# Four-layer transformer on one core: feed-forward gates by broadcast loads, last norms inside the next attentions, half tiles with gate and up in one stationary tile

## The diff under test

The gates of feed-forwards 2 and 3 are kept as (expert, token tile), transposed once in the attention before, stored to DRAM, and loaded per tile by DMAs that broadcast a row of 512 tokens to the partitions of its expert, into four slots. `side`, `wide` and `blocks` go. The norm of the last group moves from the end of feed-forwards 1 and 2 into the first steps of the rotary and the decay attention. The first weights of those attentions are loaded during the feed-forward before. The half tile of feed-forwards 0 and 3 holds 64 gate and 64 up rows in one stationary tile, so it needs one product where there were two. The diff, cut to its core:

```diff
 # feed_forward
+                def gates_of(n):
+                    g, t = divmod(n, NTL)
+                    if t < ROUTED:
+                        i = gated.index(n)
+                        if i >= 4:
+                            sp.wait_ge(hid_ready, gated[i - 4] + 1)
+                        for e, r0, r1 in spread_rows(t):
+                            sp.dma_start(gate[r0:r1, i % 4], gates[e:e + 1, g * GRP:(g + 1) * GRP].to_broadcast([r1 - r0, GRP])).then_inc(gate_loaded[i % 4], 16)
+                    elif t == ROUTED:
+                        if g >= 2:
+                            sp.wait_ge(hid_ready, (g - 1) * NTL)
+                        sp.dma_start(shared[:, g % 2], gates[shared_row:shared_row + 1, g * GRP:(g + 1) * GRP].to_broadcast([P, GRP])).then_inc(shared_loaded[g % 2], 16)
...
                 for t in range(0 if ternary else NTL):
                     sp.dma_start(ws[:, t], w[t]).then_inc(loaded[t], 16)
                     if raw is not None:
                         sp.dma_start(qs[:, t], raw[0][t]).then_inc(loaded[t], 16)
+                    if spread is not None:
+                        gates_of(t)
+                if spread is not None:
+                    for n in range(NTL, TOTAL):
+                        gates_of(n)
+                        if out is not None and n % NTL == 1 and n > NTL:
+                            store(n // NTL - 1)
+                for dst, src, arrived in ahead:
+                    sp.dma_start(dst, src).then_inc(arrived, 16)
...
-                    for a in range(parts):
+                    for a in range(up_of(t) // D):
                         for kd in range(KD):
                             last = nc.tensor.matmul(pg[:, n % 2, a, :], ...)
-                    if side is not None:
-                        if blocks is not None:
-                            pe.wait_ge(widened, n + 1)
-                        for k in range(NC):
-                            column = weigh(g * NC + k, t) if weigh else wide[:, n % 3, k]
-                            last = nc.tensor.transpose(side[:, n % 2, k * P:(k + 1) * P], column, T.ident[:])
-                        last.then_inc(wide_mm, 1)
...
-                        ch.link(nc.vector.tensor_tensor(h, act1[:, n % 2], side[:, n % 2, :], ALU.mult))
-                        nc.vector.tensor_tensor(h, h, act1[:, n % 2] if kind == "relu2" else pg[:, n % 2, 1, :], ALU.mult).then_inc(hid_ready, 1)
+                        ch.link(nc.vector.tensor_tensor(h, a1, over[lo:], ALU.mult))
+                        nc.vector.tensor_tensor(h, h, u1, ALU.mult).then_inc(hid_ready, 1)
 # rotary attention (decay attention alike, at its steps 1, 3 and 5, transposes and copies at step 7)
+                    if t == 7:
+                        pe.wait_ge(late_xn_ready, 1)
+                        for kd in range(KD):
+                            for j in range(NC):
+                                last = nc.tensor.transpose(ps[:, 1 + 2 * kd, j * P:(j + 1) * P], xn[:, j, kd * P:(kd + 1) * P], T.ident[:])
+                            last.then_inc(late_turned, 1)
...
+                    if s == GATES:
+                        pe.wait_ge(gates_ready, 1)
+                        k = into_cols()
+                        for i in range(2):
+                            last = nc.tensor.transpose(ps[:, k, i * P:(i + 1) * P], T.g2[:, 8 * i:8 * i + 8].rearrange("p e t -> p (e t)"), T.ident[:])
+                        last.then_inc(cols_mm, 1)
...
+                    if t == 0:
+                        late_centre()
+                    if t == 2:
+                        late_variance()
+                    if t == 4:
+                        late_normalise()
 # calls
-    feed_forward(nc, T, "f0", F0, "sigmoid", None, prepare=quantise, ternary=True, norms=NG - 1)
+    feed_forward(nc, T, "f0", F0, "sigmoid", None, prepare=quantise, ternary=True, norms=NG - 1, half=True)
-    feed_forward(nc, T, "f1", 8, "silu", ins["f1w"])
+    feed_forward(nc, T, "f1", 8, "silu", ins["f1w"], norms=NG - 1, ahead=[...])   # eight constants of the rotary attention
-                 prepare=dequantise, raw=(ins["f2q"], ins["gs"]))
+                 prepare=dequantise, raw=(ins["f2q"], ins["gs"]), norms=NG - 1,
+                 ahead=[(T.e_wts[:, i], ins["w3all"][i], T.e_loaded[i]) for i in range(3)])
+    feed_forward(nc, T, "f3", 17, "silu", ins["f3w"], spread=(experts_of, T.gates3, T.gates_stored, E3), out=T.out, half=True)
```

More of the change, by code:

```diff
@@ L1093, in _, with feed_forward @@
                 ch.link(nc.vector.reciprocal(T.ternary[:], T.ternary[:]))
-BLK = 16
-EX, SH = 8 * 176 // BLK, 704 // BLK
-def feed_forward(nc, T, name, NTL, kind, w, weigh=None, blocks=None, prepare=None, raw=None, ternary=False, out=None, norms=NG):
+def feed_forward(nc, T, name, NTL, kind, w, half=False, spread=None, prepare=None, raw=None, ternary=False, out=None, norms=NG, ahead=()):
     parts = 1 if kind == "relu2" else 2
@@ L1103, in feed_forward @@
     TOTAL = NG * NTL
+    HALF = NTL - 1 if half else None
+    up_of = lambda t: D if t == HALF else up_cols
     TURN = min(5, NTL - 1)
@@ L1116, in feed_forward @@
         pg, py = psum("pg", [P, 2, parts, GRP]), psum("py", [P, 2, GRP])
-        side = psum("side", [P, 2, GRP]) if weigh or blocks is not None else None
         flip = psum("flip", [P, 2, GRP]) if out is None else None
-        wide = sb("wide", [P, 3, NC, P]) if blocks is not None else None
+        spread_rows, gates, gates_stored, shared_row = spread if spread is not None else (None,) * 4
+        gate = sb("gate", [P, 4, GRP]) if spread is not None else None
+        shared = sb("shared", [P, 2, GRP]) if shared_row is not None else None
         loaded = [sem(f"loaded{t}") for t in range(NTL)]
@@ L1122, in feed_forward @@
                                                                  sem("summed"), sem("sum_mm"))
-        widened = sem("widened")
+        gate_loaded = [sem(f"gate_loaded{i}") for i in range(4)]
+        shared_loaded = [sem(f"shared_loaded{i}") for i in range(2)]
+        ROUTED = NTL if shared_row is None else max(t for t in range(NTL) if spread_rows(t)[0][0] < shared_row) + 1
+        gated = [n for n in range(TOTAL) if n % NTL < ROUTED]
         up_mm, wide_mm, act_ready, hid_ready, y_part, added = (sem("up_mm"), sem("wide_mm"), sem("act_ready"), sem("hid_ready"),
@@ L1131, in _, with store @@
             def _(sp):
+                def store(g):
+                    sp.wait_ge(added, g + 1)
+                    sp.dma_start(out.rearrange("(t p) d -> p t d", p=P)[:, g * NC:(g + 1) * NC], T.x[:, g * NC:(g + 1) * NC]).then_inc(stored, 16)
+                def gates_of(n):
[10 more added lines that the diff above has]
+                        sp.dma_start(shared[:, g % 2], gates[shared_row:shared_row + 1, g * GRP:(g + 1) * GRP].to_broadcast([P, GRP])).then_inc(shared_loaded[g % 2], 16)
                 if raw is not None:
                     sp.dma_start(gs[:], raw[1]).then_inc(g_loaded, 16)
+                if spread is not None:
+                    sp.wait_ge(gates_stored, 32)
                 for t in range(0 if ternary else NTL):
@@ L1137, in _ @@
                         sp.dma_start(qs[:, t], raw[0][t]).then_inc(loaded[t], 16)
+                    if spread is not None:
+                        gates_of(t)
+                if spread is not None:
+                    for n in range(NTL, TOTAL):
[4 more added lines that the diff above has]
+                    sp.dma_start(dst, src).then_inc(arrived, 16)
                 if out is not None:
-                    for g in range(NG):
-                        sp.wait_ge(added, g + 1)
-                        sp.dma_start(out.rearrange("(t p) d -> p t d", p=P)[:, g * NC:(g + 1) * NC], T.x[:, g * NC:(g + 1) * NC]).then_inc(stored, 16)
+                    store(NG - 1)
                     sp.wait_ge(stored, 16 * NG)
@@ L1151, in down @@
                     for k in range(NC):
[L1152 removed]
+                        last = nc.tensor.matmul(py[:, k // 2, (k % 2) * D:(k % 2 + 1) * D], hid[:, m % 3, k * P:(k + 1) * P], ws[:, t, up_of(t):up_of(t) + D],
                                                 start=(t == 0 and k % 2 == 0), stop=(t == NTL - 1), skip_group_check=True)
@@ L1223, in _ @@
                         act.wait_ge(hid_ready, n - 1)
-                    nc.scalar.activation(act1[:, n % 2], pg[:, n % 2, 0, :], func).then_inc(act_ready, 1)
-                    if blocks is not None and n + 2 < TOTAL:
-                        widen(n + 2)
+                    if t == HALF:
+                        nc.scalar.activation(act1[P // 2:, n % 2], pg[0:P // 2, n % 2, 0, :], func).then_inc(act_ready, 1)
+                    else:
+                        nc.scalar.activation(act1[:, n % 2], pg[:, n % 2, 0, :], func).then_inc(act_ready, 1)
                     if out is None and g and t == 2:
@@ L1290, in _ @@
                         dve.wait_ge(y_part, n - 2)
-                    h = hid[:, n % 3]
```

(144 more changed lines are left out.)

86 lines of the change are left out of this document (59 added, 27 removed).

## The program it belongs to

```python
x = x + L0_attn(xn) + L0_ffn(xn)     # xn = layernorm(x), again before each layer; x is 2048 tokens x 256
...
# feed-forward 0: 704 channels; feed-forward 1: 1024 channels, silu(gate) * up
# feed-forward 2: 16 experts of 128 channels
z  = einsum('th,ehi->tei', x, w_up)
a  = square(maximum(z, 0)) * wdense[:, :, None]      # wdense: weights of the 2 best experts, 0 for the rest
y  = einsum('tei,eih->th', a, w_down)
# feed-forward 3: 8 experts of 176 channels and a shared one of 704
h  = silu(x @ w_gate) * (x @ w_up)                   # per expert
routed = einsum('eth,te->th', h @ w_down, combine)
out = routed + sigmoid(x @ shared_gate_w)[:, None] * (silu(x @ sw_gate) * (x @ sw_up)) @ sw_down
```

## The kernel as it stood

| | us |
|---|---|
| median of 3 runs | 5377.7 (5375.22 to 5377.79) |
| profiled execution, its own time | 5368.24 |
| span of the profile | 5366.5 |
| TensorE busy | 5157.1 (96%) |
| VectorE busy | 3250.6 (61%) |
| ScalarE busy | 2770.8 (52%) |
| mean granted TensorE clock | 0.984 of full speed |

### One profiled run, no edit

One profiled execution on the slowest core, in us unless ns is written; L12 is line 12 of the kernel. 1 busy time (PEld: TensorE's weight loads), 2 busy tenths in 40 slices (PEclk: granted clock), 3 DMA queues, 4 the chain that ended last, 5 costly groups with the idle time before them and its releaser, 6 DMA issues. The chain is left out here.

```text
span 5366.5 us, 139231 instructions
## 1 busy us (share of the span) xinstructions
PE 5157.1 (96%) x58978; PEld 3445.3 (64%) x58978; DVE 3250.6 (61%) x7451; ACT 2770.8 (52%) x6000; POOL 1899.5 (35%) x2353
## 2 busy tenths in 40 slices
PE   6999999999999989999999998999998999999999
PEld 3666666666666665777777654333566677677565
DVE  6999999999999963444444326766444444444222
ACT  5888888888787841555555413666312222222111
POOL 4888888888888840000000002000000111111000
PEclk9999999999999989999999997999999999999999
DMA  1000000000000000000000000000101211121100
GB/s 32 7 8 12 8 8 8 8 7 8 12 8 25 3 2 12 11 13 11 15 13 9 28 0 9 1 1 1 63 1 49 70 63 63 69 70 63 54 5 8
DMA packets 34220, 114.65 MB, mean 21 GB/s; under 512 B 4417, under 2 KB 9793, under 8 KB 33601
## 3 DMA queue, kind: packets, MB, share of 16 engines
q1 hardware_dynamic: 33600, 105.74, 5.8%
HBM read 103.63 MB, written 2.10 MB: 20 GB/s over the span
## 5 line engine op out<-in xcount | busy, mean ns | idle before, releaser
L719 POOL TENSOR_TENSOR d_kq<-d_kq,d_tot 128x512 f32<-128x512 f32 x448 | 526.6, 1176 | 91.0 <-PE d_lpd L323 63.5
L825 DVE SCALAR_TENSOR_TENSOR d_qkv<-d_fr,d_wts,d_qkv 128x509 f32<-128x509 f32 (+2 forms) x576 | 427.1, 742 | 35.2 <-ACT d_qkv L663 16.1
L2042 DVE TENSOR_REDUCE r_nm<-r_ps 128x2 f32<-128x1024 f32 x256 | 312.5, 1224 | 142.8 <-PE r_ps L1870 141.8
L1240 POOL TENSOR_TENSOR f1rstd<-f1var,mhalf 128x4 f32<-128x4 f32 x4 | 4.0, 1009 | 1090.7 <-DVE f1var L1265 1090.7
L312 PE MATMUL d_fr<-xnT,d_wts 128*128 128x512 f32 x768 | 371.9, 608 | 12.6 <-DVE d_qkv L825 7.3
L2139 PE MATMUL e_pj<-xnT,e_wts 128*128 128x512 f32 x768 | 348.0, 603 | 12.2 <-DMA e_wts<-in_w3all 10.3
L1973 ACT ACTIVATE r_pT<-r_ps 128x512 f32<-128x512 f32 x512 | 276.7, 596 | 145.8 <-PE r_ps L1835 145.3
L723 POOL TENSOR_TENSOR d_kF<-d_kF,d_tot 128x256 f32<-128x256 f32 x448 | 306.2, 684 | 113.4 <-PE d_lpd L323 108.5
L1573 DVE TENSOR_TENSOR c_sc<-c_sc,c_mask 128x128 f32<-128x128 f32 x256 | 76.6, 299 | 383.1 <-PE c_sc L1425 383.1
L1470 PEld LDWEIGHTS c_po<-c_pT,c_vt 128*128 128x128 f32 x2304 | 294.7, 191 | 21.0 <-ACT c_pT L1535 9.3
L1870 PE MATMUL r_ps<-r_kT,r_qT 32*128 32x512 f32 x1024 | 300.5, 679 | 7.0 <-DVE r_nm L2042 6.3
(11 more groups left out here) (505 smaller groups left out, 13170.9 us busy)
## 6 DMA issues: line engine op xcount, KB each, us to landing
e_wts<-in_w3all SPq DMA_DIRECT2D x64, 897.0 KB, 4.5
d_wts<-in_headw SPq DMA_DIRECT2D x16, 583.5 KB, 3.7
c_wqo<-in_wqo SPq DMA_DIRECT2D x32, 256.0 KB, 2.6
f3ws<-in_f3w SPq DMA_DIRECT2D x17, 384.0 KB, 8.4
f2ws<-in_f2s SPq DMA_DIRECT2D x16, 256.0 KB, 6.1
f2qs<-in_f2q SPq DMA_DIRECT2D x16, 256.0 KB, 6.6
f1ws<-in_f1w SPq DMA_DIRECT2D x8, 384.0 KB, 7.3
f0w<-in_f0w SPq DMA_DIRECT2D x6, 384.0 KB, 6.0
```

Source lines behind the costliest of these rows:

```text
L719: return nc.gpsimd.tensor_tensor(v, v, bc(bc(by_pair(u, lv)[:, :, 0], 2, h), 1, 2), ALU.mult)
L825: return nc.vector.scalar_tensor_tensor(into, fr[:, x // 2, 0:GRP - 3 + i], tap(u, x, i), into, ALU.mult, ALU.add)
L2042: nc.vector.tensor_reduce(nm[:, u % 2, x // 4, half, i0:i0 + 2], ps[:, row_pair(row - 1):row_pair(row - 1) + 2], AX, ALU.max).then_inc(row ...
```

## Expected

The prediction took TensorE to set the pace in the steady part of the feed-forwards. Its terms summed as 58 + 14 + 27 - 10 = 89 us, so 5289 us, range 5274 to 5308.

## On the chip

The kernel now needs 1.7% less time.

| | before | after |
|---|---|---|
| median time, us | 5377.74 (5375.22 to 5378.0) | 5284.28 (5278.05 to 5286.42) |
| ratio to before, 95% interval | | 0.9825 [0.9808, 0.9842] |
| profiled execution, its own time, us | 5368.24 | 5286.42 |
| span of the profile, us | 5366.5 | 5284.6 |
| mean granted TensorE clock | 0.984 | 0.984 |

The change takes 93.5 us off the median. The two profiled executions differ by only 81.8 us: the one of before was quicker than the median of its kernel, and the one of after slower.

A forecast was written before the change was run, and what follows sets the result against it.

The forecast's parts named there:

- the four transposes per tile that spread the gates: Feed-forwards 2 and 3: removing them from TensorE saves 0.44 us a tile over 64 and 68 tiles, 58 us.
- The half tiles: Feed-forwards 0 and 3: each loses one of two gate/up products, 1.71 us, four groups in each stage, 14 us.
- The boundaries: Ends of feed-forwards 1 and 2: with norm and loads gone, 15.7 us shrinks to about 2 us, 27 us over both.
- The give-back: About 5 us lost in the rotary attention (VectorE passes) and 3 us in the decay attention (transposes on full TensorE).
- The 2 us for starting loads and gate stores: Starting loads and gate stores was to cost perhaps 2 us more, part of the 10 us subtracted.
- The way to the slower side: Feed-forward 2: slow broadcast loads make 64 tiles wait 1.6 us each, 102 us, about 5391 us; slower chance 0.02.

## Looking back

### Why the prediction was right, and which of its terms was mis-sized

The main cause is TensorE's own time in feed-forwards 2 and 3. The prediction took 58 us for the four transposes per tile that spread the gates, since TensorE was never idle there. With these transposes put back into the changed kernel, reading a constant and read by nobody, the two stages took 26.9 and 30.9 us longer, 57.8 together, and the whole kernel took 5339.7 us against 5284.3. That is by far the largest part of the 93.5 us gained. Gates from SBUF instead of PSUM and 34 us less of ScalarE work are not what paid: they were still in place in that run.

The half tiles were to bring 14 us, 1.71 us for each of eight. With the zero padding put back feed-forward 0 took 6.9 us longer from its first to its last activation, and feed-forward 3 the same, 13.8 us together.

The boundaries were the mis-sized term. The prediction took the 15.7 us between the last addition and the next product after feed-forward 2, supposed the same after feed-forward 1, left 2 us of each and so came to 27 us. The mechanism was right, the size too small: the gaps were 15.7 and 17.1 us (3233.95 to 3251.04 us), and about 1.0 and 0.9 us of them were left: 30.9 us. They were two waits in a row, not one hidden under the other. With the norms alone put back, the two feed-forwards took 10.3 and 10.8 us longer; with the loads of the next weights alone put back behind the barrier, 4.4 and 4.1.

The give-back was named rightly in one place and can't be settled in the other. The rotary attention, predicted to lose 5 us to the norm on VectorE, took 563.4 us against 558.4, and 557.0 with the norms taken out of it again. The loss lies in its first loop, which holds the norm: from TensorE's first product to its first product of scores it took 42.2 us, and 37.4 us both before the change and with the norms taken out again. The decay attention was to lose 3 us and took 3.2 us more, but in five kernels, the changed one and those with one part of the change put back, it took anything from 896.7 to 903.0 us, so this agreement shows nothing. The 2 us for starting loads and gate stores fit where they could be seen, at the start of feed-forward 2: from the first activation of feed-forward 2 to its first addition, 17 tiles long, the gain was 5.3 us (65.4 to 60.1) where the transposes of 17 tiles would give 7. What the gate stores cost was not measured.

The way to the slower side was that broadcast gate loads come too slowly and hold back the weights of feed-forward 2, with 1.6 us of waiting for each tile, a figure given without a working. Half of it happened: VectorE's waits for quantised weights behind the very first ones rose from 1.6 to 6.3 us, and in feed-forward 3 it waited four times for a gate load, 16.8 us in all. But a gate load of feed-forward 2 landed in 3.2 us, VectorE was not the engine that sets the pace, and TensorE's waits in the first group of feed-forward 2 rose by only 0.6 us, from 9.3 to 9.9; in feed-forward 3 it waited for nothing but its first weights (7.1 us, 6.9 before the change).

The sum of the forecast was 89 us; all stages but the first gained 90.7 us in the profiles, and the medians 93.5. The first stage, the delta attention, was 8.9 us longer in the changed kernel's profile. Most of that is not the change: three kernels with the very same code in this stage took 1961.6 to 1963.9 us there, against 1969.5 us. The windows of its start show what differs between the two profiles (stretch, length, busy us by engine, granted clock, DMA share, GB/s). The kernel before:

```profile
60.00:80.00 20.00, 11.10 (x42) 4.53 (x41) 12.66 (x31) 14.72 (x28) 6.00 (x10) 0.91 0.00 0
80.00:100.00 20.00, 13.18 (x213) 6.82 (x212) 17.41 (x42) 10.04 (x15) 15.88 (x19) 0.76 0.01 2
100.00:120.00 20.00, 17.88 (x409) 11.16 (x409) 15.52 (x41) 15.31 (x37) 16.97 (x22) 0.98 0.01 2
120.00:140.00 20.00, 17.84 (x489) 12.50 (x479) 17.43 (x51) 16.93 (x37) 17.09 (x23) 1.00 0.01 4
```

The changed kernel:

```profile
60.00:80.00 20.00, 10.68 (x35) 3.73 (x34) 12.39 (x28) 12.85 (x24) 5.42 (x9) 0.74 0.00 0
80.00:100.00 20.00, 13.38 (x214) 7.03 (x213) 17.33 (x43) 10.80 (x17) 15.39 (x18) 0.74 0.01 1
100.00:120.00 20.00, 17.96 (x362) 10.72 (x361) 14.43 (x37) 14.48 (x35) 16.30 (x21) 0.92 0.01 2
120.00:140.00 20.00, 17.86 (x430) 12.91 (x429) 15.52 (x43) 14.84 (x31) 14.44 (x22) 0.83 0.01 3
```

TensorE was busy for about 11 of the first 20 us in both, and in the second execution it then spent more time at the lower of its clock's two levels, 1.2 GHz (a granted clock of 0.83 against 1.00 in the last window). Its first product with the stage's output weights started at 185.4 us instead of 180.0. The clock alone does not explain this: with the half tiles padded again the same windows had 0.69, 0.88, 1.00 and 0.83, that product started at 180.8 us, and the stage took 1961.5 us. So the cause of the 8.9 us stays open.

The Trainium skill's page "TensorE: Matmul & The Clock Gate" (Part 1: The HAM clock gate) says that how many products a kernel runs at the low clock at its start varies between runs of one kernel. The granted clocks of this stretch vary likewise: from 60 to 80 us three kernels with the same code in this stage had 0.74, 0.83 and 0.91.

### What to carry to other kernels

Where one engine is busy without a gap, price a change by what it takes off that engine, measured from start to start, and do not count on work taken off the others. A serial chain at a stage's end (here a norm, then the next weights) was paid in full, and its links added up: move each into a stage where another engine sets the pace, and count what it costs there. To judge terms of a few microseconds in a kernel of five milliseconds, compare stages, because here untouched stages varied by as much as the terms.

### What the runs showed of the hardware

A float32 transpose of 128 x 128 has a record of 273 ns, but four of them moved the next product by only 0.43 to 0.44 us, 0.11 us each. The Trainium skill's page "TensorE: Matmul & The Clock Gate" (Part 4: PE-mode transpose) tells of about 275 ns in one kernel's context, beside a figure for bfloat16 in isolation; the record here agrees with the 275 ns, and the cost in a full pipeline was two fifths of it.

A load that broadcasts one row of 2 KB to 128 partitions landed in 3.2 us (median of 64), between the plain loads of the same 256 KB in the same profile: 2.6 us in the causal attention, and 4.2 and 4.6 us for the weights of feed-forward 2.

A short gap did not always spare TensorE the lower clock. In the changed kernel it was idle for 2.3 us before the rotary attention and for 2.3 us before the decay attention. The first ran at a granted clock of 1.00 at once (3237.4 to 3241.0 us), where it had been 0.53 for 4 us before the change. The second still ran at 0.53 for its first 3.6 us (4032.0 to 4035.6), hardly more than the 0.50 for 3.7 us before the change.
